# Moving the transpose of the row maxima to the start of the slot, with a new order on all four compute engines

## The chip, the cores and the metric

One core of a Trainium2 chip. The metric is the device time of one launch, in microseconds (us). The engines are named as in the profile: PE (matmul, with PEld for weight loads), DVE, ACT, POOL and SP (DMA issue).

## What is computed

Three transformer layers with conditioning, each with its own weights, over x of 32 x 256 tokens x 288 features, then a rotation of a 64-dimensional subspace. Each layer, cut to what matters:

```python
mod = silu(c) @ w_mod + b_mod            # six shifts, scales and gates per sample
xn  = ln(x) * (1 + sc1) + sh1
q, k, v = split(xn @ w_qkv + b_qkv)      # 16 heads of 18
q, k = ln(q, g_q), ln(k, g_k)            # layers 0 and 2; layer 2 with a bias; not in layer 1
o = softmax(q @ k.T * 18**-0.5) @ v
x = x + g1 * (o @ w_proj + b_proj)
h = gelu((ln(x) * (1 + sc2) + sh2) @ w1 + b1)   # 288 -> 1152
x = x + g2 * (h @ w2 + b2)
```

After layer 2: `x + ((x @ U) @ R - x @ U) @ U.T`, with U an orthonormal basis (288 x 64) and R an exponential of a skew matrix per sample.

## The kernel before

A preamble makes the modulations, the gates, U and the 32 rotations. Then each layer runs over its 32 samples in a software pipeline. One pass of the loop body, a **slot**, works on five samples at once: `nxt` (normalize x, make q, k, v), `p` = nxt-1 (normalize heads, transpose q and k, plain scores and their row maxima), `a` = nxt-2 (scores again, transposed and with the maximum subtracted, exponential, product with V, projection), `m` = nxt-3 (first MLP matmul, GELU, start of the second), `d` = nxt-4 (rest of the second MLP matmul, store; in layer 2 the rotation too). 27 slots of a layer are a hardware loop (`Fori(start, last - 2)`), the one before it has all five samples too, and the others at either end have some of them missing. Layer 2 sets `rot`; `eps` is None in layer 1.

Every engine has its own `slot` function: a list of steps written out by hand, in which the order is fixed; steps of different engines meet by semaphores (`wait(engine, name, sample, count)`). Matmuls run in fp32r with each operand split in a high and a low part, so a product is seven matmuls over the features (`tokens`, L1039), and 27 per half of the second MLP product (`M_down`, L1224; `down0` is the half that runs in slot m, `down1` the half in slot d).

The steps that matter here:

- `A_scores` (L1105, PE) writes plain scores of one pair group to two of the four banks of S; `A_max` (L867, DVE) takes their row maxima; eight of each per slot. `A_negmax` (L874) makes the negated maxima `nm4`.
- `A_turn_max` (L1113, PE) transposes `nm4`, two matmuls, and `A_shift` (L616, ACT) copies the result to `nmT`. Before, both happen late in slot p, between `qkv(4)` and the last 11 of `down0`.
- `A_scoresT` (L1131, PE, 32 matmuls, in groups of four that share the array) writes all four banks of S; for g = 0 it waits for `nmT`, for later g for both `A_exp` (L629, ACT, two per g) of the one before. `A_pv` (L1144) waits for the exponentials of its g.
- `A_turn` and `M_turn` (L1045), `A_turn_qk` (L1082), `A_turn_o` (L1154) and `A_turn_n` (L1045, out A) are transposes on PE; `A_turn_n` waits for `on`, which `A_out` (L886 to L895, DVE) makes.
- `A_oraw` (L880), `A_lo` (L852), `A_olo` (L899, L902), `M_xl` (L789, L790), `M_hl` (L858), `M_x2` (L926, L927), `A_x1` (L914 to L919), `R_x3` (L934), `A_heads_norm` (L829 to L843) are DVE steps. The projection `A_proj` (L1039, out A, wo) waits for `A_olo`.
- `A_qkv` on PE makes six 128 x 288 pieces in turn in the two banks of ABANK, and `A_qkv` on ACT (L598) copies each out. `M_gelu` (L577, ACT) waits for `M_hl` of two groups back; a table load (L621) follows the last one.
- `M_hh` (L504) and `M_residual` (L494, L496) are POOL steps.

## Time and profile before

| | |
|---|---|
| median of 3 runs | 5072.46 us (5070.25 to 5082.07) |
| the profiled execution | 5082.07 us, span 5080.3 us |
| mean granted clock of PE | 0.929 |
| busy over the span: PE, PEld | 4506.7 us (89%), 3767.7 us (74%) |
| DVE, ACT, POOL | 3663.6 us (72%), 2273.7 us (45%), 1139.6 us (22%) |
| DMA | 141.59 MB, 28 GB/s |

PE is the busiest engine. The profile's slices show it at nine tenths or more everywhere but in the preamble and around the two layer changes. The chain of work that ended last gives no share to any line here, so the reading goes by the windows and timelines of single slots.

### The profile page before, as it was taken

How to read it: one execution, taken by the hardware profiler on the slowest of the kernel's cores; microseconds unless marked ns; L12 is line 12 of the kernel's file. 1: busy time of each engine (PE TensorE's matmuls, PEld its weight loads, DVE VectorE, ACT ScalarE, POOL GpSimd, SP SyncE). 2: the span in 40 equal slices, each digit the busy share in tenths (PEclk: the TensorE clock that was granted, in tenths of full speed). 3: DMA queues.
4: the chain of work that ended last, by engine and by line, in shares of the span. 5: the costliest groups of instructions: out<-in, count | busy, mean ns of one | idle time of the engine just before them, and what ended most of it. 6: DMA issues, size and time to landing. Idle time of an engine off the chain costs nothing. (4 is left out here: it accounts for less than half of the span.)

```text
span 5080.3 us, 125326 instructions
## 1 busy us (share of the span) xinstructions
PE 4506.7 (89%) x46073; PEld 3767.7 (74%) x46073; DVE 3663.6 (72%) x7723; ACT 2273.7 (45%) x3828; POOL 1139.6 (22%) x2044
## 2 busy tenths in 40 slices
PE   6654899999999986999999999958999999999998
PEld 4543688888888875888888888757777777777776
DVE  5665788888888864676676676657777777777774
ACT  0111555555555534555554554424444444444443
POOL 1001222222222222222222222212222222222221
PEclk7576899999999997999999999978999999999999
DMA  3001100101010011101101000010000000000000
GB/s 71 20 1 41 35 25 28 28 28 28 28 28 28 26 35 44 29 28 28 28 28 28 28 28 27 22 51 23 23 25 22 25 22 25 22 25 22 25 20 18
DMA packets 122230, 141.59 MB, mean 28 GB/s; under 512 B 14446, under 2 KB 117780, under 8 KB 122112
## 3 DMA queue, kind: packets, MB, share of 16 engines
q1 hardware_dynamic: 121968, 139.75, 10.0%
q8 instruction: 80, 1.31, 0.1%
q14 instruction: 38, 0.31, 0.0%
q10 hardware_dynamic: 144, 0.22, 0.0%
HBM read 110.87 MB, written 29.06 MB: 28 GB/s over the span
## 5 line engine op out<-in xcount | busy, mean ns | idle before, releaser
L867 DVE TENSOR_REDUCE mx<-S 128x4 f32<-128x1024 f32 x768 | 920.5, 1217 | 80.3 <-PE S L1105 77.4
L629 ACT ACTIVATE pT<-S 128x1024 f32<-128x1024 f32 x768 | 745.3, 1022 | 366.5 <-PE S L1131 362.3
L577 ACT ACTIVATE hf<-M 128x512 f32<-128x512 f32 (+1 forms) x480 | 266.7, 556 | 1159.8 <-PE M L1185 672.4
L504 POOL TENSOR_SCALAR hh<-hf 128x512 fp32r<-128x512 f32 (+1 forms) x480 | 280.4, 584 | 1170.0 <-ACT hf L577 1127.2
L1131 PE MATMUL S<-qT,kT 32*128 32x256 f32 x9216 | 427.9, 296 | 64.8 <-ACT pT L629 63.4
L1105 PE MATMUL S<-kT,qT 32*128 32x256 f32 x3072 | 370.9, 336 | 84.3 <-DVE mx L867 45.9
L1131 PEld LDWEIGHTS S<-qT,kT 32*128 32x128 f32 x9216 | 331.2, 185 | 137.0 <-ACT pT L629 91.8
L1144 PE MATMUL A<-pT,V 128*32 128x256 f32 x6144 | 414.7, 388 | 19.5 <-ACT pT L629 19.5
L858 DVE TENSOR_TENSOR hl<-hf,hh 128x512 fp32r<-128x512 f32 (+1 forms) x480 | 323.8, 676 | 114.0 <-POOL hh L504 112.0
L1185 PE MATMUL M<-xh,w_hi 128*128 128x256 f32 x1728 | 393.7, 310 | 3.3 <-POOL xh L480 3.3
L1105 PEld LDWEIGHTS S<-kT,qT 32*128 32x128 f32 x3072 | 224.1, 189 | 206.2 <-DVE mx L867 82.1
L1185 PE MATMUL M<-xl,w_hi 128*128 128x256 f32 x1728 | 363.7, 295 | 4.8 <-DVE xm L790 3.9
L1224 PE MATMUL M<-w_lo,hh 128*128 128x288 f32 x1728 | 362.1, 312 | 0.0
L1185 PE MATMUL M<-xh,w_lo 128*128 128x256 f32 x1728 | 358.2, 290 | 0.0
L926 DVE TENSOR_TENSOR xbo<-M,gM 128x288 f32<-128x288 f32 x192 | 86.8, 452 | 352.2 <-PE M L1224 352.2
L1039 PE MATMUL A<-wqkv_hi,xh 128*128 128x288 f32 x1152 | 291.4, 336 | 46.1 <-ACT qs L598 19.0
L1224 PE MATMUL M<-w_hi,hh 128*128 128x288 f32 x1728 | 308.4, 305 | 4.0 <-POOL hh L504 4.0
L1185 PEld LDWEIGHTS M<-xh,w_hi 128*128 128x128 f32 x1728 | 276.7, 197 | 41.2 <-ACT hf L556 4.1
L1185 PEld LDWEIGHTS M<-xl,w_hi 128*128 128x128 f32 x1728 | 283.8, 202 | 13.8 <-DVE xm L790 13.7
L880 DVE COPY oraw<-A 128x512 f32<-128x512 f32 x192 | 132.7, 691 | 217.5 <-PE A L1144 214.7
L1224 PEld LDWEIGHTS M<-w_lo,hh 128*128 128x128 f32 x1728 | 272.2, 196 | 14.7 <-issue 14.7
L1185 PEld LDWEIGHTS M<-xh,w_lo 128*128 128x128 f32 x1728 | 279.5, 199 | 0.0
(229 smaller groups left out, 10151.8 us busy)
## 6 DMA issues: line engine op xcount, KB each, us to landing
mid<-xbo SPq DMA_DIRECT2D x64, 288.0 KB, 3.2
xld<-mid SPq DMA_DIRECT2D x64, 288.0 KB, 3.0
xa<-mid SPq DMA_DIRECT2D x64, 288.0 KB, 3.5
gA<-gates SPq DMA_DIRECT2D x96, 144.0 KB, 3.3
gM<-gates SPq DMA_DIRECT2D x96, 144.0 KB, 3.0
xld<-in_x_dram SPq DMA_DIRECT2D x32, 288.0 KB, 3.5
xa<-in_x_dram SPq DMA_DIRECT2D x32, 288.0 KB, 3.5
out_dram<-xbo SPq DMA_DIRECT2D x32, 288.0 KB, 2.2
```

Source lines behind the costliest of these rows:

```text
L504: pool.tensor_scalar(hh[:, 2 * f:2 * f + m, :].rearrange("p m c -> p (m c)"), hf[:, f % 2, 0:m * T], 1.0, 0.0, ALU.mult, ALU.add).then_inc ...
L577: act.activation(hf[:, f % 2, 0:c], MBANK[f % 2][:, 0:c], ACT.Gelu if rot else ACT.Gelu_apprx_tanh).then_inc(s["m_hf"], 1)
L629: act.activation(pT[:, g % 2, 2 * h:2 * h + 2, :], S[:, 2 * h:2 * h + 2, :], ACT.Exp, scale=float(HD) ** -0.5).then_inc(s["a_ex"], 1)
L858: dve.tensor_tensor(hl[:, 2 * f:2 * f + m, :].rearrange("p m c -> p (m c)"), hf[:, f % 2, 0:m * T], hh[:, 2 * f:2 * f + m, :].rearrange("p ...
L867: dve.tensor_reduce(mx[:, p, :, :], S[:, r:r + 2, :].rearrange("p a (t k) -> p a t k", t=NT), AX.X, ALU.max).then_inc(s["a_mx"], 1)
L880: dve.tensor_copy(oraw[:, 2 * i:2 * i + 2, :].rearrange("p m c -> p (m c)"), ABANK[i][:, :]).then_inc(s["a_o"], 1)
L1039: op = pe.matmul(out, of[:, i * P:(i + 1) * P], by[:, columns], start=(j == 0), stop=(j == len(terms) - 1))
L1105: op = pe.matmul(S[:, r, i * T:(i + 1) * T], qT[rows, 0, p // 2, i * P:(i + 1) * P], kT[rows, 0, p // 2, :], start=True, stop=True)
L1131: op = pe.matmul(S[:, a, i * T:(i + 1) * T], keys, queries, start=(j == 0), stop=(j == 3))
L1144: op = pe.matmul(ABANK[g // 2][32 * a:32 * a + 32, (g % 2) * T:(g % 2 + 1) * T], V[:, i, 4 * g + a, :], pT[:, g % 2, a, i * T:(i + 1) * T] ...
L1185: op = pe.matmul(MBANK[f % 2][:, i * T:(i + 1) * T], by[:, m * P:(m + 1) * P], of, start=(j == 0), stop=(j == len(every) - 1))
L1224: op = pe.matmul(MBANK[1 - i][:, 0:D], x[:, k, i * P:(i + 1) * P], wt[:, k, :], start=(z == 0), stop=(z == 3 * FM - 1))
```

## The change

PE: `A_turn_max` leaves the end of slot p and becomes the first step of the next slot, ahead of `A_scoresT(a, 0)`; it writes ABANK[0] instead of a bank of S and so takes over two waits that `A_pv` had. `down1` is cut 9, 9, 9 instead of 16, 6, 5 (layer 2: 14, 13 instead of 16, 11). `score(0)` and `score(1)` go ahead of `A_turn_n`, `qkv(0)` and `score(5)` ahead of `up(4)`, and `down0` is cut 14, 13 instead of 8, 8, 11.

ACT: `A_shift` goes to the start of the slot; `A_qkv(nxt, 0)` goes ahead of the last GELU and its table load.

DVE: `M_x2(d, 0)` becomes the first step of the slot; `M_x2(d, 1)` goes ahead of `A_heads_norm`; `A_lo` goes ahead of `A_out` (and of `R_x3`); `A_max(1)` and, in layers 0 and 1, `M_hl(0)` go ahead of `A_olo`; `A_x1` goes ahead of `A_max(3)`.

POOL: `M_residual` goes ahead of the first `M_hh` (and of `M_xh` in layer 2).

```diff
--- before.py
+++ after.py
@@ -526,12 +526,10 @@
                         if a is not None and m is None:
                             low_m(pool, layer, range(KC, NCH))
                         if m is not None:
+                            M_residual(m)
                             if rot:
                                 M_xh(m)
-                            M_hh(m, 0)
-                            M_hh(m, 1)
-                            M_residual(m)
-                            for f in range(2, 5):
+                            for f in range(5):
                                 M_hh(m, f)
 
                     if layer == 0:
@@ -613,7 +611,7 @@
                     def A_shift(n):
 
                         wait(act, "a_nmT", n, 1)
-                        act.activation(nmT[:, :], S[:, 3, 0:T], ACT.Identity).then_inc(s["a_nmc"], 1)
+                        act.activation(nmT[:, :], ABANK[0][:, 0:T], ACT.Identity).then_inc(s["a_nmc"], 1)
 
                     def load_table(n, i, function):
 
@@ -658,6 +656,7 @@
                         if a is not None:
                             if m is None:
                                 high_m(act, layer, range(KC))
+                            A_shift(a)
                             for i in range(2 * QUADS):
                                 A_exp(a, p, i // 2, i % 2)
                                 if nxt is not None and i == 3:
@@ -694,14 +693,14 @@
                         if m is not None:
                             M_gelu(m, 2)
                             M_gelu(m, 3)
+                        if nxt is not None:
+                            if p is None:
+                                act.wait_ge(w_lo, NCH * (layer + 1))
+                            A_qkv(nxt, 0)
                         if m is not None:
                             M_gelu(m, 4)
                         if p is not None:
                             load_table(p, 0, ACT.Exp)
-                        if nxt is not None:
-                            if p is None:
-                                act.wait_ge(w_lo, NCH * (layer + 1))
-                            A_qkv(nxt, 0)
                         if nxt is not None:
                             A_qkv(nxt, 1)
                             A_qkv(nxt, 2)
@@ -709,9 +708,6 @@
                             if eps is not None:
                                 A_square(nxt)
                             A_qkv(nxt, 4)
-                        if p is not None:
-                            A_shift(p)
-                        if nxt is not None:
                             A_qkv(nxt, 5)
                         if a is None and m is not None and layer < LAYERS - 1:
                             wait(act, "a_pr", last, 0)
@@ -946,6 +942,8 @@
                             dve.wait_ge(set_done, 14)
                         if a is not None and m is None:
                             low_m_mix(dve, layer)
+                        if d is not None:
+                            M_x2(d, 0)
                         if m is not None:
                             M_stats(m)
                         if nxt is not None:
@@ -962,44 +960,46 @@
                             if isinstance(m, int) and m == first:
                                 dve.wait_ge(v_lo, NCH * (layer + 1))
                             M_norm(m)
-                        if d is not None:
-                            M_x2(d, 0)
                         if p is not None and eps is not None:
                             A_heads_rstd(p)
-                            A_heads_norm(p, None)
                         if d is not None:
                             M_x2(d, 1)
+                        if p is not None and eps is not None:
+                            A_heads_norm(p, None)
                         if nxt is not None:
                             A_xl(nxt)
                         if a is not None:
                             A_oraw(a, 0)
                             A_oraw(a, 1)
+                        if m is not None and not rot:
+                            M_xl(m)
+                        if p is not None:
+                            A_lo(p, 0)
+                            A_lo(p, 1)
                         if d is not None and rot:
                             R_x3(d)
-                        if m is not None and not rot:
-                            M_xl(m)
                         if a is not None:
                             A_out(a)
                         if p is not None:
-                            A_lo(p, 0)
-                            A_lo(p, 1)
                             A_max(p, 0)
                         if m is not None and rot:
                             M_xl(m)
+                        if p is not None:
+                            A_max(p, 1)
+                        if m is not None and not rot:
+                            M_hl(m, 0)
                         if a is not None:
                             A_olo(a)
                         if m is not None:
-                            M_hl(m, 0)
-                        if p is not None:
-                            A_max(p, 1)
-                        if m is not None:
+                            if rot:
+                                M_hl(m, 0)
                             M_hl(m, 1)
                         if p is not None:
                             A_max(p, 2)
+                        if a is not None:
+                            A_x1(a)
                         if p is not None:
                             A_max(p, 3)
-                        if a is not None:
-                            A_x1(a)
                         if m is not None:
                             M_hl(m, 2)
                         if p is not None:
@@ -1106,11 +1106,14 @@
                                                start=True, stop=True)
                         op.then_inc(s["a_S"], 1)
 
-                    def A_turn_max(n):
-
+                    def A_turn_max(n, p):
+
+                        if p is not None:
+                            wait(pe, "a_qkvd", p, 6)
+                        wait(pe, "a_prd", n, 0)
                         wait(pe, "a_nm", n, 1)
                         for t in range(NT):
-                            op = pe.transpose(S[:, 3, t * P:(t + 1) * P], nm4[:, t, :, :].rearrange("p r h -> p (r h)"), ident[:, :])
+                            op = pe.transpose(ABANK[0][:, t * P:(t + 1) * P], nm4[:, t, :, :].rearrange("p r h -> p (r h)"), ident[:, :])
                         op.then_inc(s["a_nmT"], 1)
 
                     def A_scoresT(n, g):
@@ -1131,14 +1134,11 @@
                                     op = pe.matmul(S[:, a, i * T:(i + 1) * T], keys, queries, start=(j == 0), stop=(j == 3))
                         op.then_inc(s["a_S"], 1)
 
-                    def A_pv(n, p, g):
+                    def A_pv(n, g):
 
                         wait(pe, "a_ex", n, 2 * g + 2)
                         if g == 0:
                             wait(pe, "a_v", n, 2)
-                            wait(pe, "a_prd", n, 0)
-                            if p is not None:
-                                wait(pe, "a_qkvd", p, 6)
                         for i in range(NT):
                             for a in range(4):
                                 op = pe.matmul(ABANK[g // 2][32 * a:32 * a + 32, (g % 2) * T:(g % 2 + 1) * T], V[:, i, 4 * g + a, :],
@@ -1286,35 +1286,36 @@
                         if a is None:
                             down1(0, 27)
                         if a is not None:
+                            A_turn_max(a, p)
                             A_scoresT(a, 0)
-                            down1(0, 16)
+                            down1(0, 14 if rot else 9)
                             A_scoresT(a, 1)
-                            A_pv(a, p, 0)
+                            A_pv(a, 0)
                             if rot:
-                                down1(16, 27)
+                                down1(14, 27)
                         if nxt is not None:
                             A_turn(nxt, d, 0)
                         if a is not None:
                             if not rot:
-                                down1(16, 22)
+                                down1(9, 18)
                             A_scoresT(a, 2)
-                            A_pv(a, p, 1)
+                            A_pv(a, 1)
                         if nxt is not None:
                             A_turn(nxt, d, 1)
                         if a is not None:
                             if not rot:
-                                down1(22, 27)
+                                down1(18, 27)
                             A_scoresT(a, 3)
                         if rot and d is not None:
                             R_turn(d, nxt)
                         if a is not None:
-                            A_pv(a, p, 2)
+                            A_pv(a, 2)
                         if rot and d is not None:
                             R_z(d)
                         if m is not None and not rot:
                             M_turn(m, nxt)
                         if a is not None:
-                            A_pv(a, p, 3)
+                            A_pv(a, 3)
                         if rot and d is not None:
                             R_y(d)
                         if p is not None:
@@ -1329,10 +1330,10 @@
                             M_turn(m, nxt)
                         if not rot:
                             first_up()
+                        score(0)
+                        score(1)
                         if a is not None:
                             A_turn_n(a)
-                        score(0)
-                        score(1)
                         if rot:
                             first_up()
                         up(2)
@@ -1342,22 +1343,19 @@
                         score(3)
                         up(3)
                         score(4)
-                        up(4)
-                        score(5)
                         if nxt is not None and p is None:
                             pe.wait_ge(w_lo, NCH * (layer + 1))
                         qkv(0)
+                        score(5)
+                        up(4)
                         qkv(1)
-                        down0(0, 8)
                         score(6)
                         qkv(2)
                         score(7)
                         qkv(3)
-                        down0(8, 16)
+                        down0(0, 14)
                         qkv(4)
-                        if p is not None:
-                            A_turn_max(p)
-                        down0(16, 27)
+                        down0(14, 27)
                         qkv(5)
 
                     slots(pe, slot)
```

## Rows read from the trace of the kernel before

**Rows 1.** Windows, whole slots by layer: us, busy, then clock.

```profile
596.30:1798.80 1202.50, 1163.80 (x12350) 992.78 (x12350) 1010.75 (x2098) 633.13 (x1038) 306.24 (x558) 0.99 0.10 27
2044.30:3244.00 1199.70, 1161.09 (x12350) 990.26 (x12350) 837.00 (x1563) 600.63 (x1010) 303.45 (x557) 0.99 0.10 27
3719.90:4948.90 1229.00, 1135.39 (x11018) 933.49 (x11017) 927.08 (x1941) 587.10 (x985) 271.78 (x479) 0.97 0.08 23
```

**Rows 2.** Windows: one slot of layer 1 at full clock, one below it.

```profile
2129.40:2171.90 42.50, 41.12 (x443) 35.02 (x442) 29.92 (x57) 21.43 (x37) 10.86 (x21) 1.00 0.09 28
2342.10:2386.10 44.00, 42.62 (x443) 36.49 (x443) 30.18 (x59) 21.45 (x38) 11.89 (x23) 0.96 0.10 27
```

**Rows 3.** Timeline of PE, layer 1, slot start (start, length, work, [idle, releaser]).

```profile
2131.38 0.29 PE L1039 MATMUL A<-wqkv_mix,xm 98*128 98x288 f32 x1
2131.61 0.62 PE L1131 MATMUL S<-qT,kT 32*128 32x256 f32 x12
...
2133.66 0.96 PE L1224 MATMUL M<-w_lo,hh 128*128 128x288 f32 x6
...
2135.08 0.63 PE L1131 MATMUL S<-qT,kT 32*128 32x256 f32 x12
...
2138.61 0.63 PE L1131 MATMUL S<-qT,kT 32*128 32x256 f32 x12
...
2141.87 0.63 PE L1131 MATMUL S<-qT,kT 32*128 32x256 f32 x12
```

**Rows 4.** Timeline of ACT, the same slot.

```profile
2131.71 0.41 ACT L598 ACTIVATE vraw<-A 128x288 f32<-128x288 f32 x1 [1.92 <-PE A L1039]
2132.88 1.94 ACT L629 ACTIVATE pT<-S 128x1024 f32<-128x1024 f32 x2 [0.76 <-PE S L1131]
...
2139.88 1.94 ACT L629 ACTIVATE pT<-S 128x1024 f32<-128x1024 f32 x2 [0.68 <-PE S L1131]
```

**Rows 5.** Timeline of PE, layer 0, a wait for `nmT`.

```profile
501.75 0.63 PE L1131 MATMUL S<-qT,kT 32*128 32x256 f32 x12 [0.18 <-ACT nmT L616]
```

**Rows 6.** Timeline of PE, layer 1, late in the slot.

```profile
2165.67 0.50 PE L1105 MATMUL S<-kT,qT 32*128 32x256 f32 x4 [0.47 <-DVE mx L867]
2166.83 0.53 PE L1039 MATMUL A<-wqkv_hi,xh 128*128 128x288 f32 x2 [0.66 <-ACT qs L598]
```

**Rows 7.** Timeline of PE, layer 1, turn and projection.

```profile
2152.15 0.82 PE L1045 MATMUL A<-ident,pT 128*128 128x128 f32 x6
...
2155.77 0.53 PE L1039 MATMUL A<-wo_hi,o_hi 128*128 128x288 f32 x2
```

**Rows 8.** Timeline of DVE, layer 1, middle of the same slot.

```profile
2148.73 0.54 DVE L886 RECIPROCAL rden<-A 128x16 f32<-128x16 f32 x2
...
2150.37 0.69 DVE L852 TENSOR_TENSOR qT<-S,qT 128x512 fp32r<-128x512 f32 x1
...
2153.44 1.23 DVE L867 TENSOR_REDUCE mx<-S 128x4 f32<-128x1024 f32 x1 [0.59 <-PE S L1105]
2154.58 0.68 DVE L899 TENSOR_TENSOR o_lo<-A,o_hi 128x512 fp32r<-128x512 f32 x1
...
2155.75 0.79 DVE L858 TENSOR_TENSOR hl<-hf,hh 128x512 fp32r<-128x512 f32 x1
...
2160.73 0.44 DVE L914 TENSOR_TENSOR x<-A,gA 128x288 f32<-128x288 f32 x1
...
2163.43 0.46 DVE L919 BATCH_NORM_STATS2 stM<-x 128x6 f32<-128x288 f32 x1
```

**Rows 9.** Timeline of DVE, layer 0, head scaling.

```profile
1162.76 0.83 DVE L829 TENSOR_TENSOR qk<-qk,ny 128x288 f32<-128x288 f32 x2
...
1164.36 0.83 DVE L843 TENSOR_TENSOR qs<-qk,gam 128x288 f32<-128x288 f32 x2
```

**Rows 10.** Timeline of PE, layer 2, two waits.

```profile
3745.96 0.88 PE L1045 MATMUL A<-ident,pT 128*128 128x128 f32 x6 [1.05 <-DVE pT L895]
...
3750.49 0.80 PE L1185 MATMUL M<-xl,w_hi 128*128 128x256 f32 x2 [0.23 <-DVE xm L790]
```

## The prediction

> **What bounds the kernel now.** I first read the windows over whole slots. Layers 0 and 1 take 1202.5 and 1199.7 us for 28 slots, layer 2 takes 1229.0 us for 24, so 42.9, 42.8 and 51.2 us per slot; PE is busy for 97%, 97% and 92% of it, DVE for 84%, 70% and 75% [rows 1]. That layer 0, with 174 us more of DVE work, is as slow as layer 1 says that PE sets the pace there. A single slot takes 42.5 us at full granted clock with PE idle for 1.4 us, and 44.0 us where the clock fell in it (0.96) [rows 2]; 1199.7 = 28 x 42.53 + 9, so about six slots of 28 are of the slow kind, at 1.5 us each.
>
> Then the timeline of PE, for where the 1.4 us lie. Late in the slot `score(6)` waits 0.47 us for row maxima and `qkv(2)` 0.66 us for ACT's copy [rows 6], beyond the usual change from one kind of matmul to the next. The rest, 0.2 us, is one wait for exponentials. At the start of the slot there is none: the last `qkv(5)` matmul starts at 2131.38 and `A_scoresT(a, 0)` at 2131.61 [rows 3]. So all that a new order can win on PE in layers 0 and 1 is 1.4 us per slot, plus the slow-clock slots. Layer 2 has more, 4 us of idle PE, of which the waits for `on` and for `M_xl` are two pieces, 1.05 and 0.23 us [rows 10].
>
> **The change, part by part.**
>
> *Start of the slot.* `A_turn_max` now waits for ACT's copy of `qkv(5)`, and `A_scoresT(a, 0)`, the very next step on PE, for `A_shift`. Nothing is between them, so PE stands for a round trip. From the start of the last `qkv` matmul it is 0.33 us to ACT's copy (2131.38 to 2131.71), which takes 0.41 [rows 3, 4]; PE follows an ACT result after 0.05 us (exponentials end at 2139.88 + 1.94 = 2141.82, `A_scoresT` starts at 2141.87) [rows 3, 4]. Two transposes: the second starts 0.11 us after the first (six take 0.82, less a tail of 0.28, over five) [rows 7]. ACT again after 0.3, for a copy of 256 columns instead of 288, so 0.38; PE after 0.05. The sum 0.33 + 0.41 + 0.05 + 0.11 + 0.3 + 0.38 + 0.05 = 1.63, against 0.23 today: +1.4 us per slot, in all layers. A wait of PE for `nmT` occurs today only where the pipeline fills, 0.18 us [rows 5]; that was with nothing but the copy to wait for. Behind it queue all of PE and the exponentials. What the move takes from the end of the slot, 0.25 us of transposes, is the same work and comes back in the new place, where it is counted in the 1.4.
>
> *The cuts of `down1`.* From `A_scoresT` to the next: ACT starts 1.27 us after it (2131.61, 2132.88), two exponentials take 1.94, PE follows in 0.05: 3.27 us at least [rows 3, 4]. Today's steps are 3.47, 3.53 and 3.26 [rows 3], of the last of which 3.16 are work. One `down` matmul is 0.133 us (six in 0.96, less the last one's 0.29, over five) [rows 3]. With 9 for 16 the first step has 2.55 us of work and is bound by ACT, 3.27; with 9 for 6 the second is 3.93; with 9 for 5 the third is 3.16 + 0.53 = 3.69. Sum 10.89 for 10.26: +0.6 us in layers 0 and 1. In layer 2 (14 for 16, 13 for 11) -0.2 and +0.27, so nothing.
>
> *Middle of the slot, DVE.* Today `A_out` (from 2148.73, 1.7 us) runs while PE does `first_up`, `A_turn_n` starts without a wait at 2152.15, and `A_olo` (2154.58, two instructions, 1.1 us to 2155.7) ends just as the projection starts at 2155.77 [rows 7, 8]. Now `A_lo` (four of 0.61, 2150.37 to 2152.85) comes first: `on` is done at 2148.72 + 2.45 + 1.75 = 2152.9, `A_turn_n` starts then, and `up(2)` is 0.2 late. Then `A_max(0)`, `A_max(1)` and `M_hl(0)` (1.2, 1.2 and 0.8) [rows 8] stand ahead of `A_olo`: 2152.9 + 1.2 + 1.2 + 0.75 + 1.1 = 2157.1. The projection is 1.3 us late. A little further, `A_x1` (2160.73 to 2163.89, 3.16 us) [rows 8] now precedes `A_max(3)`, which ends at 2157.1 + 0.75 + 1.2 + 3.15 + 1.2 = 2163.3, where `score(5)` comes at 2162.9: 0.4 us. So +1.7.
>
> *Late in the slot.* `qkv(0)` and ACT's copy ahead of the last GELU and its table load: the wait of 0.66 goes, and with up(4) between `score(5)` and `score(6)` that of 0.47 too [rows 6]. With the wait of the change of kinds, 0.56 + 0.73 = 1.3 us are won, and the 0.25 of the moved transposes. Net of middle and late part: 1.7 - 1.55 = +0.2.
>
> Layer 1 is thus 1.4 + 0.6 + 0.2 = +2.2 us per slot.
>
> *Layer 0 adds the heads.* `M_x2(d, 1)` waits for the end of `down1`, 12.4 us into the slot, and is now ahead of `A_heads_norm` (1162.76 to 1165.19, 2.4 us) [rows 9], which today is over 8 us into it. It ends at 13.4 + 2.5 = 15.9, then `A_xl` and two `A_oraw` (1.1, 0.7, 0.7) until 18.3, where layer 1 would have 17.4. This 0.9 us goes down the same DVE queue to `on` and `A_olo`, so +3.1 us per slot.
>
> *Layer 2.* The start costs 1.4. `M_turn` must now wait for `R_x3`, which is behind `A_lo`, some 1.9 us, but then the scores no longer wait for `A_lo`, and `on` and `M_xl` come 0.5 us or less from where they were. The idle time there is 4 us already, so the price is between 0 (the waits absorb the start's) and 1.4; I take 0.9, nearer to the whole, since the start delays PE and ACT alike and DVE's work hides behind neither.
>
> *At nothing:* `M_x2(d, 0)` first. The statistics and norms queue behind it for some 1 us, `xn` comes 4.3 us into the slot and `A_turn` at 7; without that cover it would cost that 1 us. `M_residual`: POOL is 25% busy [rows 1] and has 4 us free ahead of `M_hh(0)`; uncovered it is 2.3 us. No DMA moves; `gM` is reloaded sooner or as now.
>
> *Clock.* The only long idle time of a slot today is the pair of late waits, 1.1 us together [rows 6], and I take it that these bring the slots of 44.0 about, where they do. The new order has a stop of about 1 us at the start, 0.7 after it and 1.1 ahead of the projection. I put slow slots at one in two instead of one in four or five: 16 more of 60, 1.5 us each, +24. The bounds are -21 (none left: 14 x 1.5) and +69 (all). The Trainium skill, "TensorE: Matmul & The Clock Gate", section "What's actually happening", has half rate as the default that activity lifts. By that more waiting can cost clock and not give it back, so that the lower bound would be 0; rows 2 agree that the slow slot costs 1.5 us.
>
> **Sum.** With 30 slots a layer (28 whole, four partial ones counted as half): 30 x (3.1 + 2.2 + 0.9) = 186, and 24 of clock, 210 us. The profiled execution took 5082, 2 of it outside the span, so 5292; it was the slowest of three, 9.6 over the median, so 5282 for a median.
>
> **Rivals.**
> 1. *The DVE order costs nothing, the round trip alone does.* If `A_lo` and the maxima find their inputs sooner than I count, the 1.7 and the 0.9 vanish: layers 0 and 1 are 1.4 + 0.6 - 1.55 = +0.45 to 0.7, layer 2 +0.9: 30 x 2.1 = 63 us, 5135. For it: DVE is only 70% busy in layer 1. Against it: `A_olo` has no slack today [rows 7, 8].
> 2. *The clock falls in each slot of layers 0 and 1.* 186 + 69: 5328; with a second fall per slot in layer 2 too (1.5 x 30) 5373. For it: layer 2, with 4 us idle, stands at 0.97 throughout [rows 1]. Against it: falls are rare where the waits are 1.1 us.
> 3. *Faster:* the round trip is covered. The one way is that ACT's copy and `A_shift` are already done when PE comes, that is if PE were late at the slot's start by 1.4 us anyway. Then the late waits' 1.3 us is kept in 60 slots and the slow slots go: -78 - 21, and 4973. It decides from a round trip below 0.6 us, and the two ACT copies alone are 0.79 [rows 4].
> 4. *No change:* layer 2 absorbs the start, and layers 0 and 1 come out even (round trip 1.4 against 1.3 won, the `down1` step hidden): 5072.
>
> **Chances.** Forecast (5220 to 5310) 0.5; rival 1 with what lies between (5095 to 5220) 0.22; rival 2 (above 5310) 0.2; rival 3 0.04; rival 4 0.04. Faster by over 0.3% (15 us, about what a measurement of this kernel can tell) 0.04, within it 0.04, slower 0.92. Range 5120 to 5370: it leaves out rivals 3 and 4 and the ends of 1 and 2.
>
> **What the profile after would show.** PE at L1131 waiting for `nmT` in every slot, over 0.4 us on the last leg, and at L1113 for ACT; steps between `A_scoresT` near 3.3, 3.9, 3.7 in layers 0 and 1; the projection waiting for `om` over 1 us; no wait at `qkv(2)`; slots of 44.7, 45.6 and 52.1 us before clock. I am wrong if the DVE chain through `A_olo` is shorter than counted, if the clock settles at another level, or if something refills PE at the slot's start.

## The result, and the profile after

The new order is slower: 5279.35 us (median of 4 runs, 5278.93 to 5279.6) against 5075.93 us for the kernel before, measured with it, a ratio of 1.040 with a 95% interval of 1.0382 to 1.0419. The profiled execution took 5279.16 us, its span 5277.4; the mean granted clock rose from 0.929 to 0.942, which alone says little, as single executions of the kernel before range from 0.927 to 0.947. Of all runs below, one of the last experiment's four (5442.36 us) is left out of its numbers as disturbed.

From the page after: PE is busy for 39 us less than before although its instructions are the same in number.

```profile
PE 4467.7 (85%) x46073; PEld 3701.5 (70%) x46073; DVE 3683.8 (70%) x7723; ACT 2297.4 (44%) x3828; POOL 1110.9 (21%) x2044
```

The windows of 27 whole slots of each layer (columns as in [rows 1]), after:

```profile
649.75:1914.51 1264.76, 1123.41 (x11907) 946.43 (x11907) 993.89 (x2024) 619.42 (x1000) 288.49 (x540) 1.00 0.09 25
2219.68:3439.18 1219.50, 1114.86 (x11907) 943.39 (x11907) 804.14 (x1510) 588.07 (x973) 290.73 (x540) 1.00 0.09 26
3759.86:5149.00 1389.14, 1247.23 (x12393) 1014.74 (x12393) 1043.40 (x2186) 664.26 (x1107) 286.07 (x540) 0.99 0.08 23
```

Divided by 27 these are 46.84, 45.17 and 51.45 us per slot; [rows 1] give 42.95, 42.85 and 51.21. So layer 0 pays 3.9 us per slot, layer 1 2.3 and layer 2 0.2, which is 173 of the 197 us between the two profiled executions; the rest lies in the partial slots and the fill at the layers' ends. The last column but two is the other half of the result: the granted clock is 1.00, 1.00 and 0.99, where [rows 1] have 0.99, 0.99 and 0.97. Windows of single slots show the two kinds:

```profile
2264.80:2310.00 45.20, 41.23 (x441) 34.88 (x441) 29.84 (x58) 21.80 (x37) 10.82 (x21) 1.00 0.10 26
4067.60:4118.90 51.30, 45.88 (x459) 37.21 (x459) 38.67 (x83) 24.58 (x42) 10.61 (x21) 1.00 0.08 23
4118.90:4170.70 51.80, 46.99 (x459) 38.65 (x459) 38.63 (x83) 24.56 (x41) 10.60 (x21) 0.97 0.08 23
```

Counted slot by slot in the 27 of each layer, the clock fell before in 8, 6 and 27 of them, and after in 2, 1 and 8. The slots without a fall are 42.5 us before [rows 2] and 46.8 and 45.1 after in layers 0 and 1.

The timeline of PE at the start of a slot of layer 1, after (the rows answer to [rows 3]):

```profile
2218.26 0.29 PE L1039 MATMUL A<-wqkv_mix,xm 98*128 98x288 f32 x1
2219.24 0.41 PE L1116 MATMUL A<-ident,nm 128*128 128x128 f32 x2 [0.69 <-ACT vraw L596]
2220.29 0.63 PE L1134 MATMUL S<-qT,kT 32*128 32x256 f32 x12 [0.65 <-ACT nmT L614]
...
2223.55 0.63 PE L1134 MATMUL S<-qT,kT 32*128 32x256 f32 x12 [0.65 <-ACT pT L627]
...
2227.48 0.62 PE L1134 MATMUL S<-qT,kT 32*128 32x256 f32 x12
...
2231.18 0.63 PE L1134 MATMUL S<-qT,kT 32*128 32x256 f32 x12
```

and ACT beside it, which answers to [rows 4]:

```profile
2218.59 0.41 ACT L596 ACTIVATE vraw<-A 128x288 f32<-128x288 f32 x1 [2.18 <-PE A L1039]
2219.68 0.38 ACT L614 ACTIVATE nmT<-A 128x256 fp32r<-128x256 f32 x1 [0.69 <-PE A L1116]
2221.56 1.94 ACT L627 ACTIVATE pT<-S 128x1024 f32<-128x1024 f32 x2 [1.49 <-PE S L1134]
```

Both legs of the round trip stand there. From the last `qkv` matmul to the first `A_scoresT` it is now 2220.29 - 2218.26 = 2.03 us, where [rows 3] have 0.23. The steps between the `A_scoresT` are 3.26, 3.93 and 3.70 us.

The three falls of the clock in layers 0 and 1 stand right behind this round trip, each 1.4 us after the slot's first `A_scoresT`. This is the window of the one in layer 1, where that step started at 2536.24:

```profile
2537.60:2541.00 3.40, 3.40 (x33) 3.12 (x36) 1.74 (x7) 1.85 (x2) 0.00 (x0) 0.50 0.00 0
```

The rest of PE's idle time in the slot that starts at 2220.29, in the order of time:

```profile
2242.52 0.87 PE L1045 MATMUL A<-ident,pT 128*128 128x128 f32 x6 [0.46 <-DVE pT L891]
...
2246.51 0.53 PE L1039 MATMUL A<-wo_hi,o_hi 128*128 128x288 f32 x2 [1.03 <-DVE om L898]
...
2252.68 0.50 PE L1105 MATMUL S<-kT,qT 32*128 32x256 f32 x4 [0.17 <-DVE mx L863]
```

`A_turn_n` and the projection, which waited for nothing before [rows 7], wait; the pair of [rows 6] is gone. DVE in the same place, to be read beside [rows 8]: two maxima and a `M_hl` run first, and `A_olo` ends at 2246.5, when PE has long been standing.

```profile
2242.46 2.35 DVE L863 TENSOR_REDUCE mx<-S 128x4 f32<-128x1024 f32 x2
2244.73 0.68 DVE L854 TENSOR_TENSOR hl<-hf,hh 128x512 fp32r<-128x512 f32 x1
2245.33 0.68 DVE L895 TENSOR_TENSOR o_lo<-A,o_hi 128x512 fp32r<-128x512 f32 x1
2246.04 0.42 DVE L898 TENSOR_TENSOR om<-A,om 32x256 fp32r<-32x256 f32 x1
```

In layer 0 there is one wait more, at `M_xl`, and the one at `A_turn_n` is longer:

```profile
1184.72 0.51 PE L1185 MATMUL M<-xl,w_hi 128*128 128x256 f32 x2 [0.80 <-DVE xm L786]
1188.97 0.88 PE L1045 MATMUL A<-ident,pT 128*128 128x128 f32 x6 [1.14 <-DVE pT L891]
1192.88 0.53 PE L1039 MATMUL A<-wo_hi,o_hi 128*128 128x288 f32 x2 [0.94 <-DVE om L898]
```

In layer 2 `A_turn_n`, which waited 1.05 us [rows 10], no longer does. `M_turn` waits instead, and `M_xl` waits longer than its 0.23 us of [rows 10]:

```profile
3784.50 0.87 PE L1045 MATMUL M<-ident,xn 128*128 128x128 f32 x6 [1.81 <-DVE xbo L930]
...
3788.44 0.50 PE L1185 MATMUL M<-xl,w_hi 128*128 128x256 f32 x2 [0.52 <-DVE xm L786]
```

### The profile page after: what moved, and what is told of

It is laid out like the page before. It is cut to its first block and busy times, and to the rows that moved or that the text cites. A ratio compares the mean times of both kernels' runs of the same rounds, so it can differ in the third digit from the quotient of the medians.

```text
span 5277.4 us, 125546 instructions
## 1 busy us (share of the span) xinstructions
PE 4467.7 (85%) x46073; PEld 3701.5 (70%) x46073; DVE 3683.8 (70%) x7723; ACT 2297.4 (44%) x3828; POOL 1110.9 (21%) x2044
## 5 line engine op out<-in xcount | busy, mean ns | idle before, releaser
L1185 PE MATMUL M<-xl,w_hi 128*128 128x256 f32 x1728 | 347.6, 284 | 40.4 <-DVE xm L786 40.4
L1105 PE MATMUL S<-kT,qT 32*128 32x256 f32 x3072 | 351.2, 337 | 30.9 <-DVE mx L863 24.0
L1185 PE MATMUL M<-xh,w_lo 128*128 128x256 f32 x1728 | 346.7, 282 | 0.0
L1224 PE MATMUL M<-w_hi,hh 128*128 128x288 f32 x1728 | 328.3, 306 | 0.0
L1105 PEld LDWEIGHTS S<-kT,qT 32*128 32x128 f32 x3072 | 209.1, 189 | 145.4 <-issue 59.6
L1224 PE MATMUL M<-w_lo,hh 128*128 128x288 f32 x1728 | 309.9, 301 | 0.0
L1045 PE MATMUL M<-ident,xn 128*128 128x128 f32 (+1 forms) x1152 | 192.5, 291 | 133.5 <-DVE xn L771 65.2
L1185 PEld LDWEIGHTS M<-xl,w_hi 128*128 128x128 f32 x1728 | 265.1, 189 | 53.3 <-DVE xm L786 53.1
L1045 PEld LDWEIGHTS M<-ident,xn 128*128 128x128 f32 (+1 forms) x1152 | 122.6, 139 | 234.6 <-issue 147.0
L1224 PEld LDWEIGHTS M<-w_hi,hh 128*128 128x128 f32 x1728 | 259.1, 192 | 25.5 <-issue 13.0
```

The source lines that it names most:

```text
L1045: return pe.transpose(bank[0:KP if c == FULL else P, (c % 2) * T + i * P:(c % 2) * T + (i + 1) * P], of, ident[:, :])
L1105: op = pe.matmul(S[:, r, i * T:(i + 1) * T], qT[rows, 0, p // 2, i * P:(i + 1) * P], kT[rows, 0, p // 2, :], start=True, stop=True)
L1185: op = pe.matmul(MBANK[f % 2][:, i * T:(i + 1) * T], by[:, m * P:(m + 1) * P], of, start=(j == 0), stop=(j == len(every) - 1))
L1224: op = pe.matmul(MBANK[1 - i][:, 0:D], x[:, k, i * P:(i + 1) * P], wt[:, k, :], start=(z == 0), stop=(z == 3 * FM - 1))
```

## The experiments

The theory was the prediction's: a round trip at the start, the `down1` cuts and a late `A_olo` make the time, less what the late order wins. The main parts were done alone on the kernel before, or undone in the kernel after. Slot lengths are those of the profiled execution; "clean" is a slot without a fall of the clock.

### The row maxima's transpose early, alone

```diff
@@ the kernel before, ACT slot and PE slot
                         if a is not None:
+                            A_shift(a)
...
-                        if p is not None:
-                            A_shift(p)
...
                         if a is not None:
+                            A_turn_max(a, p)
                             A_scoresT(a, 0)
...
-                        if p is not None:
-                            A_turn_max(p)
```

> The kernel before with one thing of the change: A_turn_max and A_shift at the start of the slot, in ABANK[0]. Theory (the round trip PE-ACT-PE is bare): in the changed kernel PE goes from the last qkv matmul to A_scoresT(a, 0) in 2.04 us for 0.23, so +1.8 us, less 0.25 us of transposes no longer late in the slot: +1.55 us per slot in layers 0 and 1 (slots of 44.1), +93 us over 60 slots; layer 2 between 0 and +46 us. In all 5170 to 5215. Rival (the DVE order is what costs, the round trip is taken in by waits further on): under 5100. On the clock: the pair of late waits stays, so falls of the clock in layers 0 and 1 should stay at about 14; if they vanish here, it is not that pair that brings them about.

Measured: 5236.69 us (5235.64 to 5246.53), ratio 1.0311 (1.0293 to 1.0329). A clean slot of layers 0 and 1 is 44.1 us, so the move alone costs 1.55 to 1.6 us net of the 0.25 us of transposes that leave the late part. Both legs are as long as in the kernel after:

```profile
2411.80 0.41 PE L1115 MATMUL A<-ident,nm 128*128 128x128 f32 x2 [0.69 <-ACT vraw L598]
2412.86 0.62 PE L1133 MATMUL S<-qT,kT 32*128 32x256 f32 x12 [0.65 <-ACT nmT L616]
```

Layer 2 goes from 51.2 to 52.9 us: it absorbs nothing of the round trip, and with that the time lies above the 5170 to 5215 us expected. This one step of the change is three quarters of its whole price.

The clock falls in 10 slots of layers 0 and 1, where 14 were before, but not in the same place: 8 of the falls begin 1.3 to 1.5 us after the first `A_scoresT`, behind the round trip, and only 2 behind the late pair, which still stands there with 0.47 and 0.66 us.

### The kernel after, with that step taken back

The reverse of the diff above, on the kernel after.

> The changed kernel with A_turn_max and A_shift back where they were (between qkv(4) and down0(14, 27), in a bank of S), all else changed. Theory (terms add): 5279 less 93 us in layers 0 and 1 and 0 to 46 in layer 2: 5140 to 5186, slots of 45.2 and 43.6 in layers 0 and 1. Rival (the DVE chain bounds the slot whatever PE does at its start): above 5240.

Measured: 5124.6 us (5123.03 to 5126.73), 1.0085 (1.0068 to 1.0102). Slots are 45.2 and 43.5 us, with no fall in the 54 of layers 0 and 1. That is below the 5140 us that were expected at least, mostly since layer 2 too gives the round trip back in full. It takes 49.9 us, 1.4 less than before: the new order there is a win of its own, which the round trip had hidden.

### The `down1` cuts alone

```diff
@@ the kernel before, PE slot
-                            down1(0, 16)
+                            down1(0, 14 if rot else 9)
...
-                                down1(16, 22)
+                                down1(9, 18)
...
-                                down1(22, 27)
+                                down1(18, 27)
```

> The kernel before with the new cuts of down1 alone (9, 9, 9; layer 2: 14, 13). Theory (a step from A_scoresT to A_scoresT has a floor of 3.27 us): +0.6 us per slot in layers 0 and 1, steps of 3.27, 3.93, 3.69, so 5076 + 36 = 5112; layer 2 unchanged. Rival (the time comes back at the late waits): within 10 us of 5076.

Measured: 5124.13 us (5118.18 to 5160.25), 1.0102 (1.0059 to 1.0145). Clean slots are 43.1, so +0.6 us, as the steps bound by ACT say. The clock fell in 9 and 9 slots, four more than before, and 41 us were added where 36 were expected.

### The late order of PE and ACT alone

```diff
@@ the kernel before, PE slot
-                        up(4)
-                        score(5)
...
                         qkv(0)
+                        score(5)
+                        up(4)
                         qkv(1)
-                        down0(0, 8)
                         score(6)
@@ and ACT's A_qkv(nxt, 0) ahead of the last GELU; down0 in 14 and 13
```

> The kernel before with the late part alone: on PE qkv(0) and score(5) ahead of up(4), down0 cut 14 and 13; on ACT A_qkv(nxt, 0) ahead of the last GELU. Theory: both late waits go, -1.3 us per slot in layers 0 and 1 (41.2), and with them the 14 slots of slow clock (-21): 5076 - 78 - 21 = 4977. If the clock still falls as before, 4998. Rival (the maxima on DVE are late instead): a wait at score(5) or score(7) takes the place, 5040 or more.

Measured: 5115.45 us (5111.62 to 5123.02), 1.0064 (1.0047 to 1.008); clean slots are 43.0 instead of 42.5. The theory missed and its rival held. The timeline of PE in layer 1:

```profile
2352.88 0.54 PE L1039 MATMUL A<-wqkv_hi,xh 128*128 128x288 f32 x2 [0.59 <-DVE x L914]
...
2357.32 0.50 PE L1105 MATMUL S<-kT,qT 32*128 32x256 f32 x4 [0.87 <-DVE mx L867]
```

`qkv(0)` needs the bank that `A_x1` reads, and with the old order of DVE that comes behind `A_max(3)`; the two waits of [rows 6] are only moved. So the late order as a whole doesn't pay with the old order of DVE. That it is `A_x1` ahead of `A_max(3)` that it needs is read from these rows; no run moved `A_x1` alone.

### ACT's copy ahead of the last GELU, and nothing else

```diff
@@ the kernel before, ACT slot
+                        if nxt is not None:
+                            if p is None:
+                                act.wait_ge(w_lo, NCH * (layer + 1))
+                            A_qkv(nxt, 0)
                         if m is not None:
                             M_gelu(m, 4)
                         if p is not None:
                             load_table(p, 0, ACT.Exp)
```

> The kernel before with one thing of the late part: ACT copies qkv(0) out ahead of the last GELU and its table load; PE's order stays. Theory (qkv(2) on PE waits only because that copy stands behind the table load): PE's wait at qkv(2) goes, 0.5 to 0.7 us per slot in layers 0 and 1, slots of 41.9: 35 us, and up to 21 more where the clock no longer falls, so 5025 to 5048 against 5083. Rival (the DVE chain of row maxima bounds the slot from score(6) on): the wait turns up at score(7) and the time stays within 10 us.

Measured: 5032.85 us (5024.52 to 5039.65), 0.9901 (0.9883 to 0.9919). One slot of layer 1 as a window:

```profile
2183.40:2225.40 42.00, 41.17 (x444) 35.08 (x442) 29.99 (x58) 21.58 (x37) 10.82 (x20) 1.00 0.10 28
```

All 54 slots are of 42.0 us and the clock falls in none; the wait of 0.47 us of [rows 6] is still there, that of 0.66 gone. So the wait of 0.47 us alone brings no fall, and the 14 falls of before need the second one; whether 0.66 us alone would bring them was not run. All 14 stand right behind the pair, but most slots with the same pair have none: the falls come two slots in a row, with five to seven slots without one between. In the slow slot of [rows 2] the two waits end at 2378.33 and 2379.49, and this is the window behind them in the kernel before:

```profile
2380.90:2384.30 3.40, 3.40 (x17) 3.23 (x16) 2.87 (x8) 0.65 (x2) 0.46 (x2) 0.51 0.00 0
```

### Layer 2's scores ahead of the turn, alone

```diff
@@ the kernel before, DVE slot (R_x3 and A_out behind), and PE slot
+                        if p is not None and rot:
+                            A_lo(p, 0)
+                            A_lo(p, 1)
...
+                        if rot:
+                            score(0)
+                            score(1)
                         if a is not None:
                             A_turn_n(a)
```

> The kernel before with, in layer 2 alone, A_lo ahead of R_x3 and A_out on DVE, and score(0), score(1) ahead of A_turn_n on PE. Theory (this is what makes layer 2 49.8 us instead of 51.2 in the run with A_turn_max late): layer 2 at 49.7 to 50.2 us, 5083 - 40 = 5043, with the clock falling in about half of its slots instead of all. Rival (the gain came from the late part or from M_x2(d, 1) first): layer 2 stays at 51.2.

Measured: 5045.17 us (5039.15 to 5049.08), 0.9923 (0.9907 to 0.994). The window of 27 slots of layer 2:

```profile
3560.33:4905.11 1344.78, 1241.02 (x12395) 1019.83 (x12394) 1033.33 (x2184) 658.74 (x1108) 306.40 (x538) 0.99 0.09 24
```

That is 49.8 us per slot, 1.4 less, and the clock falls in 11 of 27 instead of in each. `M_turn` waits 1.8 us for `R_x3` here too, but the waits for `on`, `kT` and `kT` (1.05, 0.40 and 0.69 us before) are gone.

### The heads' scaling ahead of `M_x2(d, 1)` again

```diff
@@ the kernel after, DVE slot
                             A_heads_rstd(p)
+                            A_heads_norm(p, None)
                         if d is not None:
                             M_x2(d, 1)
-                        if p is not None and eps is not None:
-                            A_heads_norm(p, None)
```

> The changed kernel with A_heads_norm ahead of M_x2(d, 1) again. Theory (what layer 0 loses beyond layer 1 comes of M_x2(d, 1) holding up the heads): layer 0 falls from 46.8 to about 45.1 per slot, 5279 - 50 = 5229; layers 1 and 2 as they are. Rival (layer 0 simply has too much DVE work behind A_lo): no change, 5279.

Measured: 5230.86 us (5226.66 to 5233.77), 1.0284 (1.0267 to 1.0301). A slot of layer 0 is 45.1 us, as in layer 1: this one place costs 1.7 us, 48 us in all.

### `A_olo` ahead of `A_max(1)` and `M_hl(0)`

```diff
@@ the kernel after, DVE slot
+                        if a is not None:
+                            A_olo(a)
                         if p is not None:
                             A_max(p, 1)
                         if m is not None and not rot:
                             M_hl(m, 0)
-                        if a is not None:
-                            A_olo(a)
```

> The changed kernel with A_olo ahead of A_max(1) and M_hl(0) again. Theory A (each wait is a term of its own, as the prediction summed them): the projection no longer waits 1.0 us, so 5279 - 60 = 5219. Theory B (DVE is one chain from A_oraw to A_max(4), and PE meets it again at score(5)): the wait moves from the projection to score(5), and the time stays within 12 us of 5279.

Measured: 5322.14 us (5317.48 to 5331.52), 1.0471 (1.0454 to 1.0489), slower than the kernel after. For the clean slot theory B held: 46.9 and 45.2 us, since the projection's wait comes back at `score(5)`. But the clock fell in 15 and 11 slots instead of 2 and 1, and those take 1.5 us more; neither theory had that. The wait at `score(5)`, and the window of the fall behind it:

```profile
2322.61 0.50 PE L1105 MATMUL S<-kT,qT 32*128 32x256 f32 x4 [1.32 <-DVE mx L863]
```

```profile
2323.30:2326.70 3.40, 3.40 (x16) 3.12 (x17) 2.72 (x3) 1.90 (x4) 0.79 (x3) 0.50 0.33 100
```

### Something to do in the round trip

```diff
@@ the kernel after, PE slot
                             A_turn_max(a, p)
+                            down1(0, 5)
                             A_scoresT(a, 0)
-                            down1(0, 14 if rot else 9)
+                            down1(5, 16 if rot else 19)
@@ the rest of down1 in 4 and 4 (layer 2: 11)
```

> The changed kernel with the cuts of down1 set around the bare stop: 5 of its 27 matmuls between A_turn_max and A_scoresT(a, 0), then 14, 4, 4 (layer 2: 5, 11, 11). Theory (the stop for nmT is bare because nothing stands in it, and a step has a floor of 3.27 us): the 5 matmuls fit in the 0.9 us, and the three steps come down from 10.9 to 9.8 us: -1.1 us per slot in layers 0 and 1, slots of 45.7 and 44.0, 5279 - 66 = 5213, layer 2 -0.3 us or nothing. Rival (the DVE chain from A_oraw bounds the slot): DVE starts that chain after the last A_pv, so it moves along; only if A_oraw were late for another reason would the time stay above 5260.

Measured: 5206.76 us (5203.01 to 5210.89), 1.0244 (1.0227 to 1.0261). Slots are 45.7 and 44.0, 1.1 us less in both layers, and no fall is left in these 54. PE has five matmuls in the second leg; the first leg stays:

```profile
2181.24 0.41 PE L1116 MATMUL A<-ident,nm 128*128 128x128 f32 x2 [0.69 <-ACT vraw L596]
2181.41 0.92 PE L1224 MATMUL M<-w_hi,hh 128*128 128x288 f32 x5
2182.30 0.62 PE L1134 MATMUL S<-qT,kT 32*128 32x256 f32 x12
```

### The two wins together

The two diffs of "ACT's copy" and "layer 2's scores", on the kernel before.

> The kernel before with the two single edits that made it faster: ACT's copy of qkv(0) ahead of the last GELU, and in layer 2 A_lo and the first two scores early. They touch different layers, so they should add: slots of 42.0, 42.0 and 49.8 us, 5022 + 5037 - 5080 = 4980 in a profile, a ratio of 0.980 to 0.984. Rival (they share the clock or the DVE queue in layer 2, where the copy moves too): above 0.988.

Measured: 4994.63 us (4994.16 to 4995.97), ratio 0.9826 (0.9809 to 0.9842). It beats both kernels. Its 27 slots per layer take 41.96, 41.97 and 49.90 us; the windows of layers 0 and 2:

```profile
641.93:1774.92 1132.99, 1110.12 (x11909) 945.55 (x11908) 986.27 (x2025) 612.98 (x1000) 292.39 (x540) 1.00 0.10 28
3515.18:4862.45 1347.27, 1246.27 (x12395) 1026.18 (x12394) 1039.01 (x2184) 658.51 (x1108) 297.87 (x538) 0.98 0.09 24
```

### The steps that were costed at nothing, taken back

```diff
@@ the kernel after, POOL slot and DVE slot
-                            M_residual(m)
...
                             M_hh(m, 0)
                             M_hh(m, 1)
+                            M_residual(m)
...
-                        if d is not None:
-                            M_x2(d, 0)
                         if m is not None:
                             M_stats(m)
...
                             M_norm(m)
+                        if d is not None:
+                            M_x2(d, 0)
```

> The changed kernel with the two parts costed at nothing put back: M_x2(d, 0) behind M_norm on DVE, M_residual behind the first two M_hh on POOL. Theory (both lie beside other work): 5279, within 8 us. Rival (M_x2(d, 0) in front holds up the norms, or M_residual the first M_hh): 5250 or less.

Measured: 5479.26 us (5455.88 to 5493.1), 1.0787 (1.0765 to 1.0809), 200 us above what was expected. POOL and DVE in layer 1, one fence each:

```profile
2624.62 1.41 POOL L496 TENSOR_TENSOR xbo<-x,gbM 128x576 f32<-128x576 f32 x1
```

```profile
2625.10 1.48 DVE L856 TENSOR_TENSOR hl<-hf,hh 128x512 fp32r<-128x512 f32 x1
2626.50 0.68 DVE L897 TENSOR_TENSOR o_lo<-A,o_hi 128x512 fp32r<-128x512 f32 x1
```

`M_hl(0)` takes 1.48 us beside POOL's sum of `M_residual`, where it took 0.68 in the kernel after. It stands ahead of `A_olo`, so the projection waits 1.95 us instead of 1.03. A clean slot is 45.6 us in both layers, 0.5 more than after in layer 1 and 1.2 less in layer 0, so what these layers lose beyond that is lost by the clock: 24 and 26 falls in 19 and 21 of the 27 slots, 18 of them for 13.7 or 20.5 us. Windows of a clean slot, and of the fall in a slow one:

```profile
2411.30:2456.90 45.60, 41.20 (x441) 34.88 (x441) 30.00 (x56) 21.78 (x36) 10.28 (x20) 1.00 0.09 26
2628.70:2649.20 20.50, 20.50 (x89) 18.04 (x88) 12.77 (x22) 4.01 (x8) 2.92 (x8) 0.50 0.08 22
```

The projection starts at 2627.68, the clock falls 1.0 us later and stays down for 20.5 us. That slot takes 54.2 us, 8.6 more than the clean one, in which the projection waits 1.95 us as well (2438.61); so the wait brings the fall about often, not each time.

### `M_residual` alone taken back

The POOL half of the diff above.

> The changed kernel with M_residual alone put back behind the first two M_hh on POOL. In the run with both small parts back the time was 5479 instead of 5279; its trace has M_hl(0) at 1.48 us (0.68 in the changed kernel) while POOL adds xbo, the projection waiting 1.95 us instead of 1.03, and the clock fallen for up to 20 us. Theory (M_residual's place is all of it, by the shared work of DVE and POOL, and the one long wait brings the clock down): 5440 to 5500. Rival (M_x2(d, 0) behind the norms is what did it): within 20 us of 5279. Third: both have a part, between 5320 and 5420.

Measured: 5374.19 us (5350.26 to 5381.86), 1.0618 (1.0549 to 1.0687), so both parts have a share. Clean slots are 45.5 in both layers, 1.3 less than after in layer 0 and 0.4 more in layer 1, and 17 of 27 slots in each have a fall. Layer 2 takes 52.1 us instead of 51.45, with a new wait of 0.4 us for row maxima. `M_residual`'s place is thus worth 95 us (71 between the profiled executions), and `M_x2(d, 0)` first, tried only with `M_residual` late, a further 105. In layers 0 and 1 the first goes with the collision: a `M_hl` of 128x512 takes 0.94 us on average in layer 1, where it took 0.74 in the kernel after, and the projection waits 1.93 us.

The second is not explained: with `M_x2(d, 0)` late or first the clean slots are alike (45.6 and 45.5) and PE has the same waits in them, and only the number and length of the falls differ, in layer 1 26 falls of 235 us together against 21 of 130. Why `M_x2(d, 0)` changes those stays open.

## Why the prediction came out, step by step

The forecast of 5282 is 3 us from the median, and by one profiled execution against the other 197 us were added where 210 were forecast. But several of its terms were wrong and made up for each other.

**Start of the slot: right mechanism, too small.** The term was +1.4 us and is 1.8 (2.03 against 0.23); net of the transposes 1.55, as the first experiment has it. The legs are 0.33 to ACT's copy, 0.41 for it, 0.24 until PE starts, 0.44 from the first transpose to ACT, 0.38, and 0.23 until PE starts again. The mis-sized part is the 0.05 us for PE following ACT, which was counted twice and is 0.24 and 0.23. It is not that PE stands idle: at 2223.55 it had been idle for 0.65 us too and started 0.05 us after the exponentials (2221.56 + 1.94 = 2223.50), and in the slot ahead of the hardware loop, whose code is written out, the same idle PE comes back after 0.05 and 0.06 us (ACT's copies end at 602.57 and 603.47):

```profile
602.62 0.44 PE L1116 MATMUL A<-ident,nm 128*128 128x128 f32 x2 [0.50 <-ACT vraw L596]
603.53 0.63 PE L1134 MATMUL S<-qT,kT 32*128 32x256 f32 x12 [0.47 <-ACT nmT L614]
```

What differs is how the waits stand in PE's queue. `A_turn_max` and `A_scoresT(a, 0)` have three waits each, the later `A_scoresT` one, and in both the wait for ACT, which ends last, is the first of the three. In the loop PE's queue goes through the other two after it, in steps of about 0.1 us, before the weight loads start at 2219.21 and 2220.29. Its records between 2218.9 and 2220.4 (PEldq is that queue; count, ns of one, first and last start):

```profile
L79 PEldq ALU_OP  x2: 36/36/36, 2219.0 to 2220.1; - x2
L79 PEldq EVENT_SEMAPHORE  x1: 51/51/51, 2219.1 to 2219.1; - x1
L79 PEldq FUSED_REGOPS  x1: 37/37/37, 2220.2 to 2220.2; - x1
```

These are 0.19 and 0.18 us, nearly the whole 0.4 us that the term lacked. The mechanism is read from the records: no run put the wait for ACT last in these lists, so what that would win is not shown either.

**The `down1` cuts: right.** 3.27, 3.93 and 3.69 were forecast and 3.26, 3.93 and 3.70 measured; +0.6 alone.

**Middle and late part: right in layer 1.** The projection waits 1.03 (1.3 forecast), `score(5)` 0.17 (0.4), `A_turn_n` 0.46 (0.2), and no wait is left at `score(6)` or `qkv(2)`. With the round trip taken back the clean slot of layer 1 is 43.5, 1.0 over before; 0.6 + 0.2 and the 0.25 of the transposes make 1.05. The late order's gain is there, but the run of it alone shows that it doesn't come without DVE's new order. Of its parts ACT's copy ahead of the last GELU wins 0.5 us without any other.

**Layer 1** was put at +2.2 and is 45.1 - 42.5 = +2.6 clean: the 0.4 us of the start.

**Layer 0: too small.** +3.1 was forecast, and +4.3 is there. 0.4 is the start's again. Behind `M_x2(d, 1)` lies 1.7 us instead of 0.9. The queue delay was right as far as it went, but it pushes `M_xl` onto POOL's `M_residual`. Timeline of DVE, then of POOL, in layer 0 after:

```profile
1181.77 1.34 DVE L785 TENSOR_TENSOR xl<-hf,xh 128x512 fp32r<-128x512 f32 x1
1183.12 1.55 DVE L786 TENSOR_TENSOR xm<-hf,xm 32x256 fp32r<-32x256 f32 x1
```

```profile
1182.63 1.76 POOL L496 TENSOR_TENSOR xbo<-x,gbM 128x576 f32<-128x576 f32 x1
```

The two take 2.89 us; with the heads' scaling first they took 1.25 + 0.93 = 2.18. Those 0.7 us and the queue's 0.9 are 1.6 of the 1.7. The split is read from the rows; what a run shows of it is that with `M_residual` late the clean slot of layer 0 is 45.5 and not 46.8, the heads' scaling being where it is after.

**Layer 2: too large.** +0.9 was forecast and +0.2 measured, as the sum of two terms that the prediction did not separate. The start costs its full 1.6 (52.9 against 51.2). The new middle wins 1.4 (two experiments, 49.9 and 49.8), of which the prediction allowed at most that the waits absorb the start's.

**At nothing: wrong for `M_residual`.** The cover held for POOL; what the term left out is that DVE's `M_xl` and `M_hl` are slowed beside it. Its early place costs in `M_xl` and saves in `M_hl(0)`, and on balance saves 95 us, most of it by way of the clock. `M_x2(d, 0)` first was wrong at nothing too, by about as much where `M_residual` is late, and its mechanism is open. No DMA became late, as forecast.

**The clock: wrong in sign.** +24 us was forecast, from more waiting to more slow slots, between -21 and +69. In the 81 whole slots counted there are 11 falls instead of 41. In layers 0 and 1, 14 slow slots of 1.5 us became 3 of 0.7, and layer 2 has 19 fewer of 0.5 (51.8 against 51.3): that gives back 28 us. The prediction had the right rows for the kernel before: it put the falls down to the pair of late waits, and all 14 stand behind it. The step that failed is the count for the new slot, one in two, which was taken from the length of its stops. Behind each stop the traces have these falls, in the 54 slots of layers 0 and 1:

- the late pair, 0.47 and 0.66 us with four matmuls between: 14 in the kernel before, 18 with the `down1` cuts alone, 2 with the round trip alone;
- the round trip at the start, 0.69 and 0.65 us with two transposes between: 8 in the run of it alone, 3 in the kernel after, 10 and 7 in the last two kernels, none with `A_olo` early, and none with one leg filled;
- the waits at `A_turn_n` and, some 4 us later, at the projection in the kernel after, 1.14 and 0.94 us in layer 0 and 0.46 and 1.03 in layer 1: none;
- one wait of 1.32 us at `score(5)`: 26;
- one wait of 1.8 to 1.95 us at the projection: in 40 of the slots with both small parts back and in 34 with `M_residual` alone back, and longer falls.

So a longer stop brings more falls, but the same stop brings 2 or 18, and slots with the same waits go with and without a fall. The stops do not decide alone. What else decides was not found, and with it stays open why the new slot, which has more of them, has fewer falls. The Trainium skill, "TensorE: Matmul & The Clock Gate", section "What's actually happening", has half rate as the default that activity lifts. The traces agree in direction for the last three of the list (up to 1.14, 1.32, 1.8 to 1.95 us), but the inference drawn from it ahead of the result, that more waiting in the slot gives no clock back, is refuted: PE is idle for longer in the slot after, and the clock falls less often.

The terms over the 27 counted slots of each layer: layer 0 27 x 4.3 = 116, layer 1 27 x 2.6 = 70, layer 2 27 x 0.2 + 19 x 0.5 = 15, clock -28, and 24 us outside these slots: 197. Forecast for the same 27 were 84, 59, 24 and 24, with 19 for the slots beyond. Layer 0 was 32 short and the clock 52 too dear; that the sum fits is luck as much as working.

**The rivals.** That the DVE order costs nothing is refuted by the 1.03 us at the projection, though the round trip alone does bring three quarters of the loss; and for layers 0 and 1 the repair that it suggests gains nothing, since the stop moves to `score(5)`. A fall in each slot did not come in the kernel after, but came in 19 and 21 of 27 where two steps costed at nothing went back. Nothing covered the round trip by itself; five matmuls put in one leg win 1.1 us per slot. Layer 2 absorbed nothing of it, so the change does not come out even.

## What to carry to other kernels

A transpose, a copy and the matmul that needs it cost a round trip between PE and ACT if nothing else stands between them in PE's queue, here 1.05 us from transpose to matmul and 1.8 us with the copy that the transpose itself waits for: put work there, or leave the pair where other matmuls hide it. Count the waits in front of such a step too. Don't only sum the idle time of a slot, but look for stops that are long or lie close together: taking one of a pair away won 0.5 us per slot directly and 0.4 more by way of the clock, and moving one POOL step, which lengthened one stop by 0.9 us with little change of the clean slot, cost 2%. When steps of DVE and POOL are moved, ask what runs beside them, not only what is queued ahead; and test the parts of a change apart, for this one held two wins, 0.9826 of the time before, under a loss of 4%.

## What the runs showed of the hardware that was not expected

- In the hardware loop PE starts 0.24 and 0.23 us after the end of ACT's result where the wait for it is the first of three, against 0.05 us where it is the only one (2223.50 to 2223.55 in the kernel after, PE idle in both cases), and 0.05 and 0.06 us for the same two steps in the slot ahead of the loop.
- A DVE `TENSOR_TENSOR` whose two inputs lie in SBUF is slowed beside a `TENSOR_TENSOR` of POOL that overlaps it: 128x512 took 1.48 us instead of 0.68, and 32x256 took 1.55 in layer 0 after, where its mean was 0.42 before. With one input from PSUM it wasn't slowed. DVE and POOL in a slot of layer 1 of the kernel after (`xm` beside `gbM`, then `kT`, which reads S, beside `xbo`):

```profile
2237.59 0.92 DVE L786 TENSOR_TENSOR xm<-hf,xm 32x256 fp32r<-32x256 f32 x1
...
2239.16 0.68 DVE L848 TENSOR_TENSOR kT<-S,kT 128x512 fp32r<-128x512 f32 x1
```

```profile
2237.01 1.23 POOL L494 TENSOR_TENSOR gbM<-gM,b 128x288 f32<-128x288 f32 x1
2238.32 1.50 POOL L496 TENSOR_TENSOR xbo<-x,gbM 128x576 f32<-128x576 f32 x1
```

  The Trainium skill, "GPSIMD Engine Reference", section "1. Specifications", has the SBUF interfaces of GpSimd shared with VectorE, with contention for DVE instructions that have two SBUF inputs; these rows agree. POOL loses too in some places: `xbo` takes 1.76 us beside `xm` in layer 0 after, and 1.40 in the slots where only `qT` or nothing of DVE runs beside it; beside `M_hl(0)` it keeps its 1.41, and DVE alone is slowed.
- The granted clock stays at 0.50 (1.2 GHz) for 20.5 us at a stretch after a stop of 1.95 us, with PE busy throughout by the record (20.50 of 20.50 us), where in layers 0 and 1 it was 3.4 us behind every shorter stop counted above. What ends a fall was not found.
- Falls come in a rhythm: in layer 1 of the kernel before in two neighbouring slots out of nine (the 7th and 8th, 16th and 17th, 25th and 26th of the 27), with the same waits in all of them.
